# Cross-attention scores from keys stored as high and low halves of the partitions

## The diff under test

The keys of each group of 64 channels are stored in a tile of their own, with the high part in that group's own 64 partitions and the low part in the other 64. A group's scores are now one 128-row product (high queries, copied to both halves, by high and low keys) and one 64-row product (low queries by high keys). Four DMAs per quarter of the queries copy the high queries into both halves. The key passes of ACT and DVE handle 64 partitions each.

```diff
@@ query_phase, SyncE
             load_early(sp)
+            for c in range(4):
+                sp.wait_ge(q_stored, 2 * c + 2)
+                for j in range(2):
+                    for r in (0, 64):
+                        sp.dma_start(qh[r:r + 64, :, j, 512 * c:512 * c + 512],
+                                     q0[64 * j:64 * j + 64, :, 512 * c:512 * c + 512].bitcast(F32)).then_inc(spread[c], 16)
@@ cross_attention_phase, tiles
-        kT = p.sb("xa_kT", [P, 2, 2, 2, SE], F32R)
+        kT = p.sb("xa_kT", [P, 2, G, SE], F32R)
-        qbd = p.sb("xa_qbd", [P, 2, 2, G, P], F32R)
+        qbh = p.sb("xa_qbh", [P, 2, G, P], F32R)
+        qbl = p.sb("xa_qbl", [P, 2, 2, P], F32R)
+        half = (slice(0, 64), slice(64, P))
@@ TensorE
-                    for g in (2 * h, 2 * h + 1):
-                        out = sc[:, g, 0:SE]
-                        pe.matmul(out, qbd[:, par, 0, g, :], kT[:, par, 0, h, :], start=True, stop=False)
-                        pe.matmul(out, qbd[:, par, 0, g, :], kT[:, par, 1, h, :], start=False, stop=False)
-                        mm = pe.matmul(out, qbd[:, par, 1, g, :], kT[:, par, 0, h, :], start=False, stop=True)
+                    for j in range(2):
+                        pe.matmul(sc[:, 2 * h + j, 0:SE], qbh[:, par, 2 * h + j, :], kT[:, par, 2 * h + j, :],
+                                  start=True, stop=False)
+                    for j in range(2):
+                        mm = pe.matmul(sc[:, 2 * h + j, 0:SE], qbl[half[j], par, h, :], kT[half[j], par, 2 * h + j, :],
+                                       start=False, stop=True)
                     mm.then_inc(s_ready, 1)
@@ POOL
-                msk = mask8[:].unsqueeze(1).unsqueeze(3).to_broadcast([P, 2, 8, L])
-                for a in range(2):
-                    src = qs[:, a, :, bass.ds(b * L, L)].unsqueeze(2).to_broadcast([P, 2, 8, L])
-                    dst = qbd[:, par, a].rearrange("p (h j) (e q) -> p h (j e) q", h=2, q=L)
-                    pool.tensor_tensor(dst, src, msk, ALU.mult).then_inc(q_ready, 1)
+                def place(dst, src, n):
+                    pool.tensor_tensor(dst.rearrange("p g (e q) -> p g e q", q=L),
+                                       src.unsqueeze(2).to_broadcast([P, n, 4, L]),
+                                       mask4[:].unsqueeze(1).unsqueeze(3).to_broadcast([P, n, 4, L]), ALU.mult).then_inc(q_ready, 1)
+
+                place(qbh[:, par], qh[:, :, :, bass.ds(b * L, L)].rearrange("p h j q -> p (h j) q"), G)
+                place(qbl[:, par], ql[:, :, bass.ds(b * L, L)], 2)
...
-            queries(0, 0)
             for b in range(2):
                 rest_of_context(b, b, 0)
+            pool.wait_ge(spread_loaded[0], 64)
+            queries(0, 0)
@@ ScalarE
-                act.activation(kT[:, par, 0, h, :], kvp[:, (par + h) % 2, 0:SE], ACT.Identity,
-                               bias=bk[:, h:h + 1]).then_inc(kh_ready, 1)
+                for j in range(2):
+                    act.activation(kT[half[j], par, 2 * h + j, :], kvp[half[j], (par + h) % 2, 0:SE], ACT.Identity,
+                                   bias=bk[half[j], h:h + 1]).then_inc(kh_ready, 1)
@@ VectorE
-                dve.wait_ge(kh_ready, b * 2 + h + 1)
-                dve.scalar_tensor_tensor(out=kT[:, par, 1, h, :], in0=kvp[:, (par + h) % 2, 0:SE], scalar=bk[:, h:h + 1],
-                                         in1=kT[:, par, 0, h, :], op0=ALU.add, op1=ALU.subtract,
-                                         accum_out=finite[:, bass.ds(b * 2 + h, 1)]).then_inc(kl_ready, 1)
+                for j in range(2):
+                    dve.wait_ge(kh_ready, b * 4 + (2 * h + j + 1))
+                    dve.scalar_tensor_tensor(out=kT[half[1 - j], par, 2 * h + j, :], in0=kvp[half[j], (par + h) % 2, 0:SE],
+                                             scalar=bk[half[j], h:h + 1], in1=kT[half[j], par, 2 * h + j, :],
+                                             op0=ALU.add, op1=ALU.subtract,
+                                             accum_out=finite[half[1 - j], bass.ds(b * 2 + h, 1)]).then_inc(kl_ready, 1)
```

More of the change, by code:

```diff
@@ L96, in rsqrt_refined, with query_phase @@
     dve.wait_ge(sem, n0 + 5)
-def query_phase(nc, io, xs, qs, finite, load_early):
+def query_phase(nc, io, xs, q0, qh, ql, spread, finite, load_early):
     with ExitStack() as st:
@@ L154, in rest @@
                     dve.wait_ge(q_stored, 2 * c + h + 1)
-                    part = [qs[:, a, h, 512 * c:512 * c + 512] for a in range(2)]
+                    part = [q[:, h, 512 * c:512 * c + 512] for q in (q0, ql)]
                     dve.scalar_tensor_tensor(out=part[1], in0=qp[:, c % 2, h, :], scalar=bq[:, h:h + 1], in1=part[0],
@@ L189, in _ @@
                     act.wait_ge(qp_ready, 2 * c + h + 1)
-                    act.activation(qs[:, 0, h, 512 * c:512 * c + 512], qp[:, c % 2, h, :], ACT.Identity,
+                    act.activation(q0[:, h, 512 * c:512 * c + 512], qp[:, c % 2, h, :], ACT.Identity,
                                    bias=bq[:, h:h + 1]).then_inc(q_stored, 1)
@@ L226, in cross_attention_weights @@
               (lambda t: t[0:64, 1, :], io[name][P:DC, :]), (lambda t: t[64:P, 1, :], io[name][P:DC, :]))
-    for name, shape in (("bk", [P, 2]), ("c_ident", [P, P]), ("c_istack", [P, L]), ("c_mask8s", [P, 8]),
+    for name, shape in (("bk", [P, 2]), ("c_ident", [P, P]), ("c_istack", [P, L]), ("c_mask4s", [P, 4]),
                         ("c_mask64", [P, 64])):
@@ L235, in cross_attention_weights, with cross_attention_phase @@
     return w
-def cross_attention_phase(nc, io, w, xs, qs, oT, finite, csum, vlx, zero_slots, zeroed, retired):
+def cross_attention_phase(nc, io, w, xs, qh, ql, spread_loaded, oT, finite, csum, vlx, zero_slots, zeroed, retired):
     with ExitStack() as st:
@@ L247, in cross_attention_phase @@
         wk, wv, bk, bo, cl = w["Wk"], w["Wv"], w["bk"], w["bo"], w["ctx_last"]
-        ident, istack, mask8, mask64, maskj = w["c_ident"], w["c_istack"], w["c_mask8s"], w["c_mask64"], w["c_maskj"]
+        ident, istack, mask4, mask64, maskj = w["c_ident"], w["c_istack"], w["c_mask4s"], w["c_mask64"], w["c_maskj"]
         zero = p.sb("xa_zero", [P, 1, D])
@@ L371, in project_k @@
                     if h == 0:
-                        pe.wait_ge(kh_ready, b * 2)
-                        pe.wait_ge(kl_ready, b * 2)
+                        pe.wait_ge(kh_ready, b * 4)
+                        pe.wait_ge(kl_ready, b * 4)
                     else:
@@ L383, in project_v @@
             def project_v(b, par):
-                pe.wait_ge(kh_ready, b * 2 + 1)
-                pe.wait_ge(kl_ready, b * 2 + 1)
+                pe.wait_ge(kh_ready, b * 4 + 2)
+                pe.wait_ge(kl_ready, b * 4 + 2)
                 for t in range(2):
@@ L398, in scores @@
                 for h in range(2):
-                    pe.wait_ge(kh_ready, b * 2 + h + 1)
-                    pe.wait_ge(kl_ready, b * 2 + h + 1)
+                    pe.wait_ge(kh_ready, b * 4 + (2 * h + 2))
+                    pe.wait_ge(kl_ready, b * 4 + (2 * h + 2))
                     if not (static(b) and b == 0):
                         pe.wait_ge(clip_ready, b * 4 + (2 * h - 2))
-                    for g in (2 * h, 2 * h + 1):
-                        out = sc[:, g, 0:SE]
-                        pe.matmul(out, qbd[:, par, 0, g, :], kT[:, par, 0, h, :], start=True, stop=False)
-                        pe.matmul(out, qbd[:, par, 0, g, :], kT[:, par, 1, h, :], start=False, stop=False)
-                        mm = pe.matmul(out, qbd[:, par, 1, g, :], kT[:, par, 0, h, :], start=False, stop=True)
+                    for j in range(2):
[4 more added lines that the diff above has]
+                                       start=False, stop=True)
                     mm.then_inc(s_ready, 1)
@@ L536, in step @@
                     rest_of_context(b + 2, par, 1 - slot)
+                if static(b) and b < 3:
+                    pool.wait_ge(spread_loaded[b + 1], 64)
                 if static(b):
@@ L710, in constants @@
         "c_mask8": (p[:, None] // HD == np.arange(8)).astype(np.float32),
-        "c_mask8s": -SCALE * (p[:, None] // HD == np.arange(8)).astype(np.float32),
+        "c_mask4s": -SCALE * (p[:, None] % 64 // HD == np.arange(4)).astype(np.float32),
         "c_mask64": (p[:, None] // L == np.arange(64) // HD).astype(np.float32),
@@ L2502, in build_program @@
                 m1 = Mem(nc, s1)
-                qs = m1.sb("qs", [P, 2, 2, N], F32R)
+                q0 = m1.sb("q0", [P, 2, N], F32R)
+                qh = m1.sb("qh", [P, 2, 2, N])
+                ql = m1.sb("ql", [P, 2, N], F32R)
+                spread = [m1.sem(f"spread{c}") for c in range(4)]
                 xw = cross_attention_weights(io, m1)
-                retired = query_phase(nc, io, xs, qs, finite, xw.load)
-                cross_attention_phase(nc, io, xw, xs, qs, oT, finite, csum, vlx, zero_slots, (zeroed, NZ), retired)
```

(2 more changed lines are left out.)

## The computation

```python
q = (query @ Wq + bq).reshape(B, Nq, H, D).transpose(0, 2, 1, 3)
k = (key_value @ Wk + bk).reshape(B, Nkv, H, D).transpose(0, 2, 1, 3)
v = (key_value @ Wv + bv).reshape(B, Nkv, H, D).transpose(0, 2, 1, 3)
attn = jnp.einsum('bhqd,bhkd->bhqk', q, k) * scale
attn = jnp.clip(attn, -CLAMP, CLAMP)
attn = jax.nn.softmax(attn, axis=-1)
x = jnp.einsum('bhqk,bhkd->bqhd', attn, v).reshape(B, Nq, Cq)
return x @ Wo + bo
```

## Baseline

| | |
|---|---|
| median of 3 executions | 1355.35 us (1347.0 to 1355.77) |
| profiled execution, its own time | 1360.71 us |
| its span | 1358.9 us |
| TensorE (PE) busy | 1121.2 us, 83% |
| DVE busy | 764.7 us, 56% |
| POOL busy | 730.8 us, 54% |
| ACT busy | 599.2 us, 44% |

### Profiler output for the unedited kernel

How to read it: one execution, slowest core, us unless ns; L and a number is a source line. 1 busy time by engine, 2 the same in 40 slices (tenths; PEclk the granted TensorE clock), 3 DMA queues, 4 the chain that set the end, 5 groups by cost and what they waited for, 6 DMA issues and landing times. The chain is left out here.

```text
span 1358.9 us, 28104 instructions
## 1 busy us (share of the span) xinstructions
PE 1121.2 (83%) x8613; PEld 1031.6 (76%) x8614; DVE 764.7 (56%) x2381; ACT 599.2 (44%) x1387; POOL 730.8 (54%) x788
## 2 busy tenths in 40 slices
PE   5799999999999985298999529999994427988992
PEld 2699999999999974287677319999994226877992
DVE  6566666666666645754566462333334757565464
ACT  1455555555555532243666424444442522333330
POOL 0577777777777760344788103344442236657631
PEclk9899999999999987698999758999998558989996
DMA  3611122111221101191000121111112342533305
GB/s 104 205 57 50 50 66 62 54 50 50 62 66 50 51 5 51 67 353 67 1 0 0 48 80 42 48 31 46 43 50 80 119 158 94 168 95 85 101 1 193
DMA packets 65538, 102.08 MB, mean 75 GB/s; under 512 B 10327, under 2 KB 43418, under 8 KB 64850
## 3 DMA queue, kind: packets, MB, share of 16 engines
q1 hardware_dynamic: 58098, 81.84, 18.8%
q0 software_dynamic: 6816, 15.44, 4.0%
q10 hardware_dynamic: 576, 4.19, 0.8%
HBM read 82.48 MB, written 22.15 MB: 77 GB/s over the span
## 5 line engine op out<-in xcount | busy, mean ns | idle before, releaser
L1754 POOL DMA_INDIRECT yg<-e_y,target x71 | 80.9, 1140 | 164.7 <-DVE e_y L1924 122.5
L427 PE MATMUL xa_ob<-xa_v,xa_pT 128*128 128x65 f32 x1024 | 135.9, 277 | 0.2 <-DVE xa_pT L647 0.2
L489 POOL TENSOR_TENSOR xa_qbd<-qs,xw_c_mask8s 128x512 fp32r<-128x512 f32 x128 | 131.9, 1052 | 2.3 <-ACT xa_pr L577 2.2
L1748 POOL DMA_INDIRECT e_x<-rows,source x71 | 70.2, 989 | 106.7 <-DVE source L1743 76.7
L427 PEld LDWEIGHTS xa_ob<-xa_v,xa_pT 128*128 128x128 f32 x1024 | 127.3, 195 | 0.3 <-DVE xa_pT L647 0.3
L577 ACT ACTIVATE xa_pr<-xa_pr,xa_nm 128x257 f32<-128x257 f32 x256 | 109.6, 500 | 35.2 <-DVE xa_nm L643 35.2
L2301 PE MATMUL e_yb<-e_w2s,e_hTs 128*128 128x256 f32 x768 | 102.6, 297 | 19.9 <-DVE e_hTs L2406 19.8
L560 ACT ACTIVATE xa_kT<-xa_kvp,xw_bk 128x258 fp32r<-128x258 f32 x128 | 61.0, 477 | 130.1 <-PE xa_kvp L381 122.6
L2301 PEld LDWEIGHTS e_yb<-e_w2s,e_hTs 128*128 128x128 f32 x768 | 99.9, 205 | 21.4 <-issue 21.3
L636 DVE TENSOR_SCALAR_CACHE_REDUCE xa_pr<-xa_sc 128x257 f32<-128x257 f32 x256 | 98.1, 421 | 24.3 <-PE xa_sc L407 24.3
L2331 ACT ACTIVATE e_h<-e_hb,rc_F_b 128x512 f32<-128x512 f32 x64 | 43.5, 690 | 144.6 <-PE e_hb L2285 108.5
(11 more groups left out here) (324 smaller groups left out, 3155.1 us busy)
## 6 DMA issues: line engine op xcount, KB each, us to landing
e_w<-in_F_W SPq DMA_DIRECT2D x16, 1024.0 KB
w<-in_W SPq DMA_DIRECT2D x24, 512.0 KB, 10.1
xa_ctx<-in_ctxT SPq DMA_DIRECT2D x32, 257.0 KB, 3.1
xa_ctx<-in_ctxT SPq DMA_DIRECT2D x64, 128.5 KB, 3.1
xa_vb<-vlx SPq DMA_DIRECT2D x64, 128.0 KB
yg<-xa_zero SPq DMA_DIRECT2D x4, 1024.0 KB, 10.1
nT<-yg SPq DMA_DIRECT2D x8, 512.0 KB, 4.5
o_y<-yg ACTq DMA_DIRECT2D x4, 1024.0 KB, 7.4
```

Source lines behind the costliest of these rows:

```text
L427: mm = pe.matmul(ob[:, 65 * g:65 * g + 65], pT[:, par, g, t, :], v[:, vs, t, g, :], start=(g == 0 and t == 0), stop=(g == G - 1 and t == 1 ...
L489: pool.tensor_tensor(dst, src, msk, ALU.mult).then_inc(q_ready, 1)
L1754: return pool.indirect_dma_start(out=out, out_offset=bass.IndirectOffsetOnAxis(ap=index, axis=0), in_=rows, in_offset=None, bounds_check=2 ...
```

## Measured

Change in run time: +0.52%.

| | before | after |
|---|---|---|
| median of 29 executions each | 1353.59 us | 1361.08 us |
| lowest to highest | 1345.71 to 1359.95 | 1348.79 to 1370.03 |
| ratio, 95% interval | | 1.0052 [1.0034, 1.0070] |
| profiled execution, its own time | 1360.71 us | 1355.68 us |
| its span | 1358.9 us | 1353.9 us |

The kernel became half a per cent slower. The profiled execution of after happens to be one of its shorter ones; its span is 5.0 us under that of before. This difference lies behind cross-attention, in code that the change doesn't touch: from the first matmul of the next phase (515.30 us before, 516.36 after) to the end of the span it is 843.6 us before and 837.5 after. So what follows compares the cross-attention phase, element by element.

The account below looks back on a forecast made before the run. The prediction took TensorE to bound the cross-attention stage. From 1355.4 us it subtracted 33 for 64 shorter elements and added 4 for the start, giving about 1326 us, range 1312 to 1342.

Parts of the forecast that it names:

- TensorE is the bound: Cross-attention stage: TensorE busy all 170 us with 1,471 matmuls 0.116 us apart; DVE, ACT and POOL have less work.
- The saving: Cross-attention scores: 4 of 12 products per element removed, 4 x 0.116 = 0.46 us less.
- the forecast of 0.46 to 0.59 us per element: Cross-attention: predicted net gain of each batch element, 64 times, 29 to 38 us in all.
- The two 64-row products of a pair run together: Cross-attention scores: short products use opposite array halves and different PSUM banks; if each pair overlaps, 0.23 us more goes.
- The way it could end slower: Cross-attention scores: 64-row matmuls beside 128-row ones cost their whole 285 ns, 0.68 against 0.46 us saved; 1373 us, slower 0.05.
- The passes of ACT and DVE grow by 0.9 us: Cross-attention key passes: each becomes two of the same length, about 0.9 us more per element on both, below TensorE's time.
- The 0.1 us that DVE was to take back of a full gain: Cross-attention: DVE's store of transposed probabilities gates the next transposes and moves ahead only about 0.3 us, returning some 0.1 us.
- A gain of 0.69 us: Cross-attention: the most TensorE could move ahead per element, with products removed and both short pairs overlapping.
- The start costs 3 to 4 us: Start of cross-attention: context load queues behind the last 1 MB of copied queries, an estimated 3 to 4 us.

## Afterwards

### Why the prediction was wrong

It forecast 1326 us, about 2% faster; the changed kernel takes 1361.08 us against 1353.59. The main cause of that outcome is that TensorE's stream loses its overlap where a product with 64 rows follows one with 128, or the other way round, and each such change costs 0.17 to 0.19 us. An element had 4 of them, 0.69 to 0.74 us; what they bought was 4 products fewer and two pairs running together, about 0.70 us. The two cancel: 6.957 us per element after, 6.942 before. What makes the kernel slower, and not equal, is by the traces the start of the phase, where the first scores come 4.2 us later; no run tests this part.

**TensorE is the bound.** Right. With all eight products over 128 rows, and the split key passes and the copies of the queries left in, an element took 6.476 us and the kernel 1327.24 us against 1356.87 on the same chip, ratio 0.9797 [0.9770, 0.9825].

**The saving: 4 of 12 score products go, 4 x 0.116 = 0.46 us per element.** This is the step that failed, and the forecast of 0.46 to 0.59 us per element rested on it; measured, an element got 0.015 us longer. The step priced the four 64-row products that remain at no more than the stream's 0.116 us, a spacing read where every product has 128 rows: there the next weights load while the matmul runs. The runs showed that this ceases at a change of the row count. The 64-row pair began 0.42 us after the first of two 128-row products instead of 0.24, and its weight load started only with it. Giving the third product of each group 64 rows in the kernel before, and changing nothing else, made it 1443.49 us in the one execution taken, 1.488 us more per element for 8 changes. In the changed kernel, putting the two 64-row pairs of an element behind one another, which leaves two of the four changes, gave 1340.65 us, 0.346 us less per element.

The weight loads there take 183 to 190 ns, as much as a change costs. Whether the price is the load that is no longer hidden, or a wait for the matmuls ahead of it, these runs don't separate.

The Trainium skill (TensorEngine Tiling (Array Packing), "Key Properties") says that changing the tiling mode, not just the tile, drains the TensorE. The runs agree that a change of row count costs time, 0.17 to 0.19 us for products of 258 columns. The forecast drew on another page of the Trainium skill (TensorE: Matmul & The Clock Gate, "Part 3: Packing small matmuls — row/col tiling"), by which matmuls in distinct row groups run concurrently. That held too, as a second pair added 0.12 us; the forecast counted on it and put the way into the other mode and back at nothing.

**The two 64-row products of a pair run together in opposite halves of the array, which saves 0.23 us more.** Right: with the two pairs in a row the second added 0.12 us, not 0.24. But it comes with at least two changes, which cost more than it gives: 0.346 against 0.23 us, and an element of 6.611 us against 6.476 with eight 128-row products.

**The way it could end slower: a 64-row matmul next to a 128-row one doesn't overlap and costs its whole 285 ns, 1373 us in all.** This names the lost overlap, and it had a chance of 0.05. It puts the price on each 64-row product, 0.169 us above the stream's 0.116, where the runs put it on each change: two 64-row pairs in a row pay for two changes and not for four. That its 0.68 us for four products lies so near the 0.69 to 0.74 us of four changes is luck, as there are four of each here. It also left out that the pairs run together, 0.23 us per element, which is why it came out high, at 1373 for the measured 1361.08. A row of before could have raised the chance: a matmul of this stream takes 285 ns, more than twice its spacing of 0.116 us, so a lost overlap is dear, and no 64-row product stood in the scores' stream to show that it stays.

**The passes of ACT and DVE grow by 0.9 us and stay off the path.** Right, at about 1 us each; 486 and 471 ns per pass, so halving the partitions saved nothing. The 0.1 us that DVE was to take back of a full gain didn't appear: with full rows the element was shorter by 0.466 us, all of four products. A gain of 0.69 us, for which it was meant, was never reached.

**The start costs 3 to 4 us, as the context load queues behind the copies of the queries.** The size was about right, by luck, as it was estimated for a wait that isn't there. ACT had its data 4.7 us after the load's issue, against 4.9 before. The cost lies ahead of the load: SyncE could issue the last four copies only when the last queries were stored, from 38.45 us on, and took until 43.12, and all engines enter the phase together, at 43.85 instead of 40.25. The first scores came 4.2 us later.

Of the measured loss of 4.6 to 9.5 us, the steady stage (64 x 0.015) and the start account for 5.2 as a sum. The two traces don't confirm it down to the end of the phase: there the last element's scores begin 3.6 us later and the first matmul of the next phase 1.1 us later, in part because the traced execution of before waited 5.84 us for one context load, and the one of after at most 1.5. Whether later stages add to the loss wasn't tried.

### What to carry to other kernels

A matmul's price in a full stream holds only among matmuls of the same row count. Before shortening some of them, count the changes of row count that this puts into the stream; here 0.18 us each, half as much again as a whole product of 258 columns. Either keep all rows and let zero weights do the selecting, which gave 2% here (1327.24 us), or collect the short products so that the stream changes once each way, which gave 1.2% here (1340.65 us). And when TensorE reads as fully busy, compare its matmul count and the weight loads' busy and idle time: the lost time stood there (1,371 matmuls in 170 us for 1,471, loads 157.04 us busy for 170), while the matmuls' rows had 0.0 us of idle time. Last, a copy that can be issued only behind the last result of a phase lengthens that phase, here by 3.6 us.

### What the runs showed of the hardware

- A 128-row product of 258 columns costs about 0.12 us in a stream of its kind (the mean over all matmuls of the stage is 0.116). A change to 64 rows or back adds 0.17 to 0.19 us (0.346 us for two, 1.488 us for eight).
- Two 64-row products in opposite halves of the partitions, into different groups of the score tile, take the time of one: a second pair behind the first adds 0.12 us (0.44 against 0.32), and two 128-row products with a single 64-row one behind them take 0.75 us, with a pair 0.74.
- A pass over 64 partitions takes as long as one over 128: 486 against 476 ns on DVE, 471 against 477 ns on ACT.
- DVE read one half of the partitions and wrote the low parts into the other in 486 ns a pass, where the pass that stayed in place over all 128 took 476.
- The last four 256 KB copies within SBUF took SyncE's queue 4.67 us to issue, 1.17 us each. All sixteen are spread over 16.72 us, which includes waits for the queries.
